# Chunks of seven steps instead of four, and the record between the two stages stored chunk by chunk

**Profiler page.** The page is one execution under the profiler, slowest core; times in us unless marked ns, Lnnn a source line. Parts: engine busy times, 40 slices in busy tenths (PEclk is TensorE's granted clock), DMA queues, the critical chain, the costliest instruction groups (busy, mean ns, idle before and its releaser), DMA issues. The chain is left out here.

```text
span 5587.1 us, 260286 instructions
## 1 busy us (share of the span) xinstructions
PE 5388.1 (96%) x103687; PEld 4266.7 (76%) x103687; DVE 4344.0 (78%) x8904; ACT 4104.5 (73%) x9010; POOL 3900.2 (70%) x2071
## 2 busy tenths in 40 slices
PE   7999999999999999999999999999999998899987
PEld 5777777777777777777777777777777776788776
DVE  6888888888888888888888888888888887233333
ACT  6777777777777777777777777777777775555554
POOL 5888888888888888888888888888888887000000
PEclk9999999999999999999999999999999999899999
DMA  4555555555555555555555555555555554899998
GB/s 118 156 155 158 152 161 156 155 161 154 156 159 153 158 158 155 157 156 154 161 153 155 159 154 157 155 155 159 153 156 155 155 160 129 340 415 415 406 376 322
DMA packets 544184, 1050.54 MB, mean 188 GB/s; under 512 B 99730, under 2 KB 301442, under 8 KB 544130
## 3 DMA queue, kind: packets, MB, share of 16 engines
q1 hardware_dynamic: 544130, 1049.79, 59.7%
HBM read 522.97 MB, written 314.70 MB: 150 GB/s over the span
## 5 line engine op out<-in xcount | busy, mean ns | idle before, releaser
L307 POOL TENSOR_TENSOR lg<-lg,mx 113x784 f32<-113x784 f32 x1024 | 1673.7, 1634 | 25.3 <-DVE mx L621 24.6
L615 DVE TENSOR_TENSOR lg<-s_bank,bias 113x784 f32<-113x784 f32 x1024 | 994.2, 971 | 526.0 <-PE s_bank L388 462.7
L472 ACT ACTIVATE pT<-p_bank 98x784 f32<-98x784 f32 x1024 | 843.6, 824 | 635.9 <-PE p_bank L372 605.7
L621 DVE TENSOR_REDUCE mx<-lg 113x16 f32<-113x784 f32 x1024 | 993.4, 970 | 56.9
L372 PE MATMUL p_bank<-identity,lg 113*98 113x113 f32 x8192 | 962.3, 260 | 4.5 <-ACT ou L484 2.3
L287 POOL TENSOR_TENSOR oT<-ou,rden 128x784 f32<-128x784 f32 x256 | 533.0, 2082 | 607.0 <-DMA rden<-rden_rows 607.0
L372 PEld LDWEIGHTS p_bank<-identity,lg 113*98 113x98 f32 x8192 | 839.9, 127 | 94.4 <-issue 61.9
L280 POOL TENSOR_TENSOR rs<-tok_var,minus_half 112x14 f32<-112x14 f32 x261 | 676.2, 2591 | 222.8 <-DVE tok_var L573 211.1
L885 ACT ACTIVATE y<-bbank,c_col,a_col 128x256 f32<-128x256 f32 x816 | 459.8, 564 | 345.5 <-PE bbank L847 308.2
L954 DVE TENSOR_TENSOR yo<-bbank,xr 128x512 f32<-128x512 f32 x392 | 262.3, 689 | 521.4 <-DMA out<-yo 371.5
L388 PEld LDWEIGHTS s_bank<-kB,qT 32*49 32x49 f32 x32768 | 384.7, 118 | 358.0 <-issue 285.2
(11 more groups left out here) (107 smaller groups left out, 9508.8 us busy)
## 6 DMA issues: line engine op xcount, KB each, us to landing
xr<-x_rec SPq DMA_DIRECT2D x102, 2048.0 KB, 15.7
x_rec<-rec SPq DMA_DIRECT2D x256, 784.0 KB, 5.3
va<-vv SPq DMA_DIRECT2D x1024, 192.0 KB
xs<-in_x SPq DMA_DIRECT2D x256, 392.0 KB, 4.8
rec<-in_x SPq DMA_DIRECT2D x256, 392.0 KB, 4.7
rden<-rden_rows SPq DMA_DIRECT2D x256, 392.0 KB
out<-yo SPq DMA_DIRECT2D x98, 1024.0 KB, 11.3
va<-vv SPq DMA_DIRECT2D x512, 8.0 KB
```

Source lines behind the costliest of these rows:

```text
L307: nc.gpsimd.tensor_tensor(lv, lv, mx[d % 2][:, :, None].to_broadcast([QR, NH * GP, N]), ALU.subtract).then_inc(shifted, 1)
L472: nc.scalar.activation(pT[d % 2][:, :].rearrange("p (w n) -> p w n", n=N), p_bank[0:N2, :, :].rearrange("p g (w n) -> p (g w) n", n=64)[:, ...
L615: nc.vector.tensor_tensor(lg[d][:, :, :, :], s_bank[0:QR, :, 0:GP * N2].rearrange("p j (g e) -> p j g e", g=GP), bias[:, :, None, :].to_br ...
L621: nc.vector.tensor_reduce(mx[d % 2][:, :], lg[d][:, :, :, :].rearrange("p j g (h m) -> p (j g h) m", m=N), AX_X, ALU.max).then_inc(max_rea ...
```

**Starting point.**

| what | value |
|---|---|
| median of 3 runs (lowest, highest) | 5590.09 us (5576.33, 5599.39) |
| the profiled execution, and its span | 5589.3 us, 5587.1 us |
| busy: PE, DVE, ACT, POOL | 5388.1 (96%), 4344.0 (78%), 4104.5 (73%), 3900.2 (70%) us |
| DMA: moved, mean rate | 1050.54 MB, 188 GB/s |
| DMA busy share by fortieth of the span | 4 to 5 tenths up to slice 33, then 4899998 |
| loads of a chunk (L798) | x102, 2048.0 KB, 15.7 us from issue to landing |
| stores of a chunk (L803) | x98, 1024.0 KB, 11.3 us |
| stores of a strip's record (L223) | x256, 784.0 KB, 5.3 us |
| VectorE idle before L954 | 521.4 us, of it 371.5 behind the store of yo |

**Computes.**

```python
x = x + _L0_conv_ref(_ln_c(x), w_q, w_k, w_v, w_o, b_o, rel_bias)   # windows: softmax(q k + bias) v, then w_o, b_o
t = _to_tokens(x)                                                   # (16, 12544, 128)
t = t + _L0_ffn_ref(_ln_t(t), W, V, gamma, beta)

def _L0_ffn_ref(x, W, V, gamma, beta):
    Wx = jnp.einsum('bti,hi->bth', x, W)
    flat = Wx.reshape(B * T, H)
    mean = jnp.mean(flat, axis=0)
    var = jnp.var(flat, axis=0)
    Wx = ((flat - mean) * jax.lax.rsqrt(var + BN_EPS) * gamma + beta).reshape(B, T, H)
    Vt = V.T
    def step(yt, wx_t):
        yt = jax.nn.sigmoid(wx_t + yt @ Vt)
        return (yt, yt)
    _, ys = jax.lax.scan(step, y0, jnp.swapaxes(Wx, 0, 1))
    return jnp.swapaxes(ys, 0, 1)
```

**Modification.** A chunk is seven steps instead of four (CS = 7), and the warm-up is 14 steps (two chunks) instead of 16 (four chunks). The record in DRAM is laid out as 56 chunks of 512 columns of 7 tokens, so that the 7 KB that one partition of phase A holds are one column's part of one chunk; a strip's record is written by two transfers of 56 partitions, and a chunk is one run of 3584 KB. The output's layout in DRAM is as it was. The warm-up's chunks go into buffers 2 and 3, and the loads of the first real chunks into buffers 0 and 1 wait for nothing. As a chunk now has an odd number of steps, the PSUM banks are picked by the step's number over all chunks.

```diff
--- before.py
+++ after.py
@@ -30,9 +30,9 @@
 VROW = NW * HP * 2 * HS * 2 // 2
 REC = 2 * C
 HALF = ST // 2
-CS = 4
+CS = 7
 NG = 4
-WARM = 16
+WARM = 14
 LN1_EPS, LN2_EPS, BN_EPS = 1e-6, 1e-5, 1e-5
 SAME = 1e-6
 TINY = 1e-20
@@ -53,6 +53,11 @@
 def at_strip(dram, strip):
 
     return dram[bass.ds(strip, 1)].rearrange("s p t c -> (s p) t c")
+
+
+def by_chunk(x1_rec):
+
+    return x1_rec.rearrange("s p t c -> (s p t c)").rearrange("(q n e) -> q n e", q=HALF // CS, e=CS * REC)
 
 
 def at_least(eng, semaphore, value):
@@ -220,7 +225,10 @@
                 if exists(s - 3):
 
                     sp.wait_ge(evac["u"], 2 * (s - 2))
-                    sp.dma_start(at_strip(x1_rec, s - 3), rec[1 - par][:, :, :]).then_inc(rec_out[1 - par], 16)
+                    for h in range(2):
+                        sp.dma_start(by_chunk(x1_rec)[:, bass.ds(2 * (s - 3) + h, 1), :].rearrange("q n e -> (q n) e"),
+                                     rec[1 - par][PW // 2 * h:PW // 2 * (h + 1), :, :].rearrange("p t c -> p (t c)"))\
+                            .then_inc(rec_out[1 - par], 16)
                 if exists(s + 1):
 
                     sp.wait_ge(evac["v"], 2 * (s + 2))
@@ -234,7 +242,7 @@
                 if exists(s - 1):
 
                     if exists(s - 3):
-                        sp.wait_ge(rec_out[1 - par], 16 * nth(half, par, -3))
+                        sp.wait_ge(rec_out[1 - par], 32 * nth(half, par, -3))
                     sp.dma_start(rec[1 - par][:, :, 0:C], at_strip(x, s - 1)).then_inc(x_kept[1 - par], 16)
                 if exists(s + 4):
 
@@ -250,7 +258,7 @@
 
             bodies(sp, body)
             for i in range(2):
-                sp.wait_ge(rec_out[i], 16 * (NS // 2))
+                sp.wait_ge(rec_out[i], 32 * (NS // 2))
 
         @block.gpsimd
         def _(pool):
@@ -652,7 +660,7 @@
     CHUNKS = HALF // CS
     WCH = WARM // CS
     TOKENS = float(NS * ST)
-    recs = x1_rec.rearrange("s p t c -> (s p t) c").rearrange("(g p u) c -> p g u c", g=NG, u=HALF)
+    recs = by_chunk(x1_rec).rearrange("q (g p) e -> q p g e", g=NG)
     outs = out.rearrange("(g p u) c -> p g u c", g=NG, u=HALF)
     with ExitStack() as ctx:
         def sb(name, shape, dt=F32):
@@ -728,7 +736,7 @@
 
                 if self.warm:
                     return 1
-                return self.p * ((CHUNKS - b + 3) // 4) + 2 + whole(q, b, 4)
+                return self.p * ((CHUNKS - b + 3) // 4) + 1 + b // WCH + whole(q, b, 4)
 
             def stores(self, par, q):
                 return self.p * (CHUNKS // 2) + 1 + whole(q, par, 2)
@@ -744,7 +752,7 @@
             first, last = 4, 4 * ((ps.n - 3) // 4)
             if ps.warm or last - first < 8:
                 for q in range(-1, ps.n + 1):
-                    body(ps, q, q % 4)
+                    body(ps, q, (q + (WCH if ps.warm else 0)) % 4)
                 return
             for q in range(-1, first):
                 body(ps, q, q % 4)
@@ -791,12 +799,15 @@
                         b = (k4 + d) % 4
 
                         starts = isinstance(q, int) and q + d < 4
-                        if ps.warm or (isinstance(ps.p, int) and starts):
+                        if ps.warm or (isinstance(ps.p, int) and starts and q + d < WCH):
+                            pass
+                        elif isinstance(ps.p, int) and starts:
                             at_least(sp, z_psum, HALVES * CS * (ps.base + (0 if starts else q + d - 3)))
                         else:
                             sp.wait_ge(yo_ready, CS * (ps.tail_base + (0 if starts else q + d - 3)))
-                        sp.dma_start(xr[b][:, :, :, :],
-                                     recs[:, :, bass.ds(CS * (ps.offset + q + d), CS), :]).then_inc(x_in[b], 16)
+                        sp.dma_start(xr[b][:, :, :, :].rearrange("p g u c -> p g (u c)"),
+                                     recs[bass.ds(ps.offset + q + d, 1), :, :, :].rearrange("q p g e -> (q p) g e"))\
+                            .then_inc(x_in[b], 16)
                 if has(ps, q - 1) and not ps.warm:
                     par = (k4 - 1) % 2
                     sp.wait_ge(yo_ready, CS * (ps.tail_base + q))
@@ -828,7 +839,7 @@
             def turn_in(k4, k, h):
 
                 for i in range(2):
-                    nc.tensor.matmul(z_bank[h][k % 2][:, 128 * i:128 * i + 128], xr[k4][:, 2 * h + i, k, C:REC],
+                    nc.tensor.matmul(z_bank[h][(CS * k4 + k) % 2][:, 128 * i:128 * i + 128], xr[k4][:, 2 * h + i, k, C:REC],
                                      identity[:, :], is_transpose=True, start=(i == 0), stop=False, skip_group_check=True)
 
             def body(ps, q, k4):
@@ -844,7 +855,7 @@
                                 pe.wait_ge(start_ready, 1 if ps.warm else ps.p + 2)
 
                             at_least(pe, y_ready, HALVES * step + h - 1)
-                            nc.tensor.matmul(z_bank[h][k % 2][:, 0:HC], v_aT[:, :],
+                            nc.tensor.matmul(z_bank[h][(CS * k4 + k) % 2][:, 0:HC], v_aT[:, :],
                                              y[:, (par * CS + k - 1) % (2 * CS), HC * h:HC * h + HC],
                                              start=False, stop=True, skip_group_check=True).then_inc(z_psum, 1)
                         if k < CS - 1 and has(ps, q):
@@ -854,7 +865,7 @@
                     if not ps.warm and has(ps, q if k else q - 1):
 
                         done = CS * (ps.tail_base + q) + k
-                        use = (k - 1) % 2
+                        use = (CS * k4 + k - 1) % 2
                         at_least(pe, yo_ready, done - 2)
                         if k == 0:
                             pe.wait_ge(y_ready, HALVES * step)
@@ -882,7 +893,7 @@
                     for h in range(HALVES):
                         idx = (CS * (ps.base + q) + k) * HALVES + h
                         act.wait_ge(z_psum, idx + 1)
-                        nc.scalar.activation(y[:, par * CS + k, HC * h:HC * h + HC], z_bank[h][k % 2][:, 0:HC],
+                        nc.scalar.activation(y[:, par * CS + k, HC * h:HC * h + HC], z_bank[h][(CS * k4 + k) % 2][:, 0:HC],
                                              ACT.Sigmoid, bias=c_col[:, :], scale=a_col[:, :]).then_inc(y_ready, 1)
 
             def one_pass(ps):
```

**Effect.** Run time went down by 0.8%.

The changed kernel takes 5537.78 us (median of 6 runs, 5534.82 to 5545.16) against 5585.01 us for the kernel before (6 runs, 5565.77 to 5599.39): a ratio of 0.992, 95% interval 0.9899 to 0.9941, or 47 us less. The profiled execution took 5534.82 us, its span is 5532.3 us.

The account below looks back on a forecast made before the run. TensorE bounds the first stage, the DMA engines the recurrence. From 4759 us, 310 MB at 398 GB/s take 779 us, to about 5540; a 33 us tail gives 5573, a layout gain up to 28 less; likeliest 5566 us, range 5535 to 5602.

Parts of the forecast that it names:

- Phase A costs nothing: First stage, held by TensorE (592 of 600 us busy): one more store issue per strip hides behind it, counted as 0.
- The forecast's way to a slower kernel: First stage's record stores: two transfers to places 3.67 MB apart delay each of 256 strips by 0.2 us, ending at 5625 us.
- The gap behind the warm-up closes: Start of the recurrence: warm-up fills two of four buffers, so the first two real chunks load at once; 15 us of gap.
- The same mean rate: Recurrence: DMA share is full and bytes per step stay, so 310 MB pass at the old 398 GB/s in 779 us.
- The slowing from 413 to 374 GB/s: Recurrence: if strided reads over the old record cause the falling rate, the new layout gives back up to 28 us, 5545.
- The longer end: Tail of the recurrence: some 14 steps (25 us) and a 1.8 MB store (about 8 us), 33 us against 24.

**Why the prediction was right, and where it was not.**

The main cause: with chunks of seven steps more is queued ahead, and the 16 DMA engines, which drift apart in both kernels, no longer use that up within one pass. In the kernel before, the engines' reports of one transfer moved apart by about 1.5 us in every 100 us, and when the first was some 6.3 us ahead of the last, with chunks of 7.7 us, the rate began to fall from 415 to about 370 GB/s for the rest of the pass. In the changed kernel the drift was much the same, but with chunks of 13 us the rate held 421 GB/s up to a distance of 10 us, which was reached only as the loads ran out. What shows it is the kernel before with one added wait for all transfers in mid-pass: the distance went back from 6.2 to 0.4 us, the rate stayed at 415 GB/s to the last load, and the time fell from 5593.1 to 5562.8 us, as much as four output buffers instead of two gave (5557.2 against 5587.9 us). The fall is about half of what phase B gained; the rest is the hole behind the warm-up (some 15 us) and larger packets (some 11 us), less a longer end.

Point by point:

- **Phase A costs nothing. Right.** Two stores per strip to places 3.67 MB apart left TensorE busy 591.57 of 600 us (592.15 before). With the old layout and the single store put back, the changed kernel took 5536.7 us against 5537.8. The forecast's way to a slower kernel, 0.2 us more per strip and 5625 us, did not show.
- **The gap behind the warm-up closes. Right, and nearly the size.** The sum took 15 us of gap from the old trace. With the wait for the warm-up put back in the changed kernel, phase B was 15.6 us longer and the median 19.8 us higher. With chunks of seven steps that gap is the larger one: by the DMA share it lost some 15 us, against 13 us in the kernel before.
- **The same mean rate, because the engines' share is full and no byte is saved. Wrong; this is the step that failed.** The sum let 310 MB pass at the old mean of 398 GB/s in 779 us. From the first load to the landing of the last one 310 MB did pass, in 745 us, which is 416 GB/s; between 4830 and 5400 us the rate went from 407 to 421 GB/s. Two things were hidden in the full share. A packet has a fixed part: in the traces a write of 1536, 2048 and 3584 bytes took 65, 84 and 140 ns, which is some 9 ns and 0.037 ns per byte, and reads of 4096 and 7168 bytes took 160 and 275 ns. Splitting the loads into 4 KB and 3 KB a row lowered the rate from 421 to 413 GB/s and made phase B 13.3 us longer. Splitting the stores into 2 KB and 1.5 KB lowered it to 418 GB/s at first. And the share counts packet times, and these grew in the fall (2 KB packets from 84 to 102 ns on the mean): with a share of 0.98 to 1.00 it had the look of a full queue at 366 GB/s.
- **The slowing from 413 to 374 GB/s, if it comes from reads spread over the old record, is worth up to 28 us. The size right, the cause wrong.** With chunks of seven steps the old layout kept 421 GB/s; with chunks of four, reading each chunk from one run still fell to 369 GB/s and took 5591.5 us. The drift cost 26.7 us: 23.3 us that phase B won by the added wait, and 3.4 us that this wait itself cost in the changed kernel. These are single traces; the medians with and without the wait differ by 30.3 us. That the change took the slowing away is luck, as far as the forecast goes: nothing in it ties the slowing to the size of a chunk.
- **The longer end. Right.** From the last load on 33 us against 24 was forecast; from the landing of the last load to the end it is 33.6 us against 21.0.

The sum with what was measured, up to the landing of the last load: 26.7 us for the drift; 15.6 us for the start; for the packets an estimate, as the rate before the fall went from 415 to 421 GB/s and about 310 MB pass at it, 310/0.415 - 310/0.421 = 10.6 us; and 3.5 MB less that pass in this time (313.7 MB before, 310.2 after), some 8 us at 421 GB/s. Against them stands the end, 12.6 us longer. Together -26.7 - 15.6 - 10.6 - 8 + 12.6 = -48 us, where phase B of the two traces differs by 49.4 us and the medians by 47.2 us. With terms from single traces, some of them uncertain by several us, so close a match is partly luck. The forecast of 5566 us counted on the start and the end, gave the slowing, which it took for the layout's, only a part of its weight, and put the packets at nothing; so the gain was 47 us where it said 24, and the time came out near the low end of the range, 5535 us.

The Trainium skill, "DMA: Bandwidth & Descriptors", section "Why small descriptors are slow (HBM only)", states a fixed overhead of about three 32-byte beats per packet. For pairs of a 4 KB read with a 2 KB write, and of a 7 KB read with a 3.5 KB write, an estimate from it is (128 + 64 + 6) / 192 = 1.031 and (224 + 112 + 6) / 336 = 1.018, a difference of 1.3%. The trace agrees: 421 / 415 is 1.4%. The same page, section "Latency and other measured facts", tells of low rates where rows lie at pitches of 512 KiB and more that are large powers of two; at the 392 KB of the old record no such loss shows (421 GB/s with and without it).

**What to carry to other kernels.**

In a long stretch that the DMA engines bound, look at the rate over time and not only at the share: a rate that falls at a full share late in the stretch can be the engines drifting apart until all wait for the slowest. More bytes in flight (larger chunks, or more buffers at the point that gates the issue) puts it off, and one wait for everything in the middle costs 3.4 us here and gave 23 us net. Also let a warm-up leave some buffers free, so that the first real loads don't wait for it, and count the longer end against every larger chunk.

**What was not expected of the hardware.**

- The 16 DMA engines drift apart steadily, 1.4 to 1.7 us per 100 us, whatever the layout and the packet sizes tried, and a wait for all of them resets it (6.2 to 0.4 us).
- When the drift has used up the queue, one engine is 8 us behind fifteen that are level, and the rate falls by more than that engine's lag would give: 415 to 370 GB/s is 11%, the drift 1.5%. Engines that stand idle are not most of it either: between 5400 and 5500 us of the kernel before fewer than 16 packets are under way in 16% of the time, which makes some 3% of the engines' time. The rest is longer packets: the share of 2 KB packets that took over 1.3 times the median rose from 0.2% (4830 to 5200 us) to 27% (5400 to 5540 us), their mean from 84 to 102 ns. Why these packets slow down when the engines are out of step was not tried and stays open.
- The kernel before varies more (5565.77 to 5603.69 us over all its runs) than the same kernel with one wait added (5561.55 to 5566.44 us in 4 runs). That the fall begins at another point in each run would explain it; only one run of each was profiled, so this is argued, not shown.
